# Expert layers on 64-token slots: two slots to a block, fp32r products, and the routing done batch by batch

### Which function is being tuned?

```python
def ffn(x, weight, scale, expert_masks, router_w):      # x: layer-normed tokens
    logits = einsum('bsd,ed->bse', x, router_w)          # E = 32 experts
    probs = softmax(logits); top1_w = max(probs); top1_idx = argmax(probs)
    w_scaled = clip(round(weight / 0.5), -1, 1) * scale[:, None]     # 256 x 256
    for e in range(32):                                   # each token keeps its own expert's row
        y = x @ (w_scaled * expert_masks[e]).T
        out = where(top1_idx == e, y * top1_w, out)
x = x + 0.5 * ffn(layernorm(x))
```

### Which lines change?

- An expert's tokens are padded to slots of 64 rather than 128. A block of 128 gathered rows holds two slots; there are 48 blocks instead of 64 tiles.
- The gathered block is split in two fp32r halves: ScalarE writes the high one, VectorE the remainder. Each slot's 64 columns stand in 128 columns of which the others are zero, so that both slots add into one 128 x 256 result: 2 slots x 2 chunks x 2 halves = 8 fp32r products. The expert matrices are declared fp32r.
- Logits come from TensorE with tokens on the partitions. VectorE chooses for each batch between the normalising of one batch and the next. The ranks are summed by TensorE from the one-hot rows and a running sum of earlier tiles.
- The product of masks and weights moves from GpSimd to VectorE, one eighth per batch, from a double buffer. Loops of GpSimd, VectorE, ScalarE and SyncE are unrolled; the indirect DMAs read their indices in place.

```diff
+        SLOTROWS = 64
+        BLOCKS = (NT * P + E * (SLOTROWS - 1) + P - 1) // P
+        BLOCKS = (BLOCKS + 2 * GR - 1) // (2 * GR) * (2 * GR)
+        NSLOT = BLOCKS * P // SLOTROWS
...
-            def expert_weights(self, pool):
...
+            def expert_weights(self, dve, raw_masks, n):
+                dve.wait_ge(self.masks[n], 16)
+                dve.tensor_tensor(arena[:, n * 2048:(n + 1) * 2048].rearrange("p (e n) -> p e n", e=4),
+                                  raw_masks[:, n % 2, :].rearrange("p (e n) -> p e n", e=4),
+                                  wq[:, :].unsqueeze(1).broadcast_to([P, 4, KC * C]),
+                                  ALU.mult).then_inc(self.experts_ready, 1)
...
# GpSimd
+                    pool.memset(turned[:, :, :, :].bitcast(F32), 0.0).then_inc(zeroed, 1)
...
+                    for n in range(BLOCKS):
+                        if n >= GR:
+                            pool.wait_ge(gatT_psum, n - GR + 1)
+                        pool.indirect_dma_start(gat[:, n % GR, :], None, xn_dram,
+                                                bass.IndirectOffsetOnAxis(ap=src_i[:, n:n + 1], axis=0),
+                                                bounds_check=last_token, oob_is_err=False).then_inc(gathered[n % GR], 16)
# VectorE
+                    def choose(b):
+                        h = b % 2
+                        cols = slice(b * TPB * E, (b + 1) * TPB * E)
+                        dve.wait_ge(logits_psum, b + 1)
+                        lg = te(pb[:, 4 + h, 0:TPB * E])
+                        dve.tensor_reduce(best[:, h, :], lg, AX_X, ALU.max)
+                        dve.drain()
+                        dve.tensor_tensor(te(shifted[:, cols]), lg, best[:, h, :].unsqueeze(2).broadcast_to([P, TPB, E]),
+                                          ALU.subtract).then_inc(logits_read, 1)
+                        dve.drain()
+                        dve.scalar_tensor_tensor(te(cand[:, cols]), te(shifted[:, cols]), 0.0, rev_b, ALU.is_ge, ALU.mult)
+                        dve.drain()
+                        dve.tensor_reduce(rank_of[:, h, :], te(cand[:, cols]), AX_X, ALU.max)
+                        dve.drain()
+                        dve.tensor_tensor(te(onehot[:, cols]), rev_b,
+                                          rank_of[:, h, :].unsqueeze(2).broadcast_to([P, TPB, E]), ALU.is_equal)
+                        dve.drain()
+                        for t in range(b * TPB, (b + 1) * TPB):
+                            dve.tensor_tensor(earlier[:, t + 1, :], earlier[:, t, :], te(onehot)[:, t, :], ALU.add)
+                            last = dve.drain()
+                        last.then_inc(onehot_ready, 1)
...
+                    for b in range(NBATCH):
+                        if b + 2 < NBATCH:
+                            stats_of(b + 2)
+                        if b + 1 < NBATCH:
+                            normalise(b + 1)
+                        choose(b)
+                        if load:
+                            load.expert_weights(dve, raw_masks, b)
...
+                    for t in range(NT):
+                        dve.tensor_scalar(lo_hot[:, t, :], iota_p, lo_f[:, t:t + 1], None, ALU.is_equal)
+                        dve.tensor_scalar(hi_both[:, t, 0, :], iota_p[:, 0:BLOCKS], hi_f[:, t:t + 1], float(t + 1),
+                                          ALU.is_equal, ALU.mult)
+                        dve.tensor_scalar(hi_both[:, t, 1, :], iota_p[:, 0:BLOCKS], hi_f[:, t:t + 1], part_no,
+                                          ALU.is_equal, ALU.mult).then_inc(hots_ready, 1)
...
+                    def low(n):
+                        dve.wait_ge(hi_ready, n + 1)
+                        dve.tensor_tensor(halves(n, 1), block_rows(n), halves(n, 0).bitcast(F32),
+                                          ALU.subtract).then_inc(lo_ready, 1)
+                    low(0)
+                    low(1)
+                    for n in range(BLOCKS):
+                        if n + 2 < BLOCKS:
+                            low(n + 2)
+                        dve.wait_ge(y_psum, n + 1)
...
# TensorE
+                    turn(0)
+                    for b in range(NBATCH):
+                        if b + 1 < NBATCH:
+                            turn(b + 1)
+                        route(b)
+                        if b >= 2:
+                            ranks(b - 2)
...
+                            if n % 2 == 0 and n + 2 < 2 * GR:
+                                turn_block(n + 2)
+                                turn_block(n + 3)
+                            w0 = [pe.snap(fours[n // 2] // E ** (2 * (n % 2) + q) % E * (KC * C)) for q in range(2)]
+                            pe.wait_ge(lo_ready, r * (2 * GR) + (n + 1))
                             pe.wait_ge(y_ready, r * (2 * GR) + (n + 1))
...
+                            for q in range(2):
+                                for k in range(KC):
+                                    for part in range(2):
+                                        at = (q * KC + k) * P
+                                        last = pe.matmul(pb[:, 4 + n % 4, 0:C], turned[:, n % 4, part, at:at + P],
+                                                         arena[:, bass.ds(w0[q] + k * C, C)],
+                                                         start=(q + k + part == 0), stop=(q * k * part == 1))
```

More of the change, by code:

```diff
@@ L29 @@
 E = 32
-NSLOT = 64
 EPS = 1e-5
@@ L258, in __init__, with expert_masks @@
                 self.experts_ready = sem("experts_ready")
-            def expert_weights(self, pool):
[L262 to L266, removed]
+            def expert_masks(self, sp, raw_masks, n):
+                if n >= 2:
+                    sp.wait_ge(self.experts_ready, n - 1)
+                sp.dma_start(raw_masks[:, n % 2, :], ffn_masks[:, n * 2048:(n + 1) * 2048]).then_inc(self.masks[n], 16)
@@ L271, in ffn, with halves, block_rows @@
+        BLOCKS = (NT * P + E * (SLOTROWS - 1) + P - 1) // P
+        BLOCKS = (BLOCKS + 2 * GR - 1) // (2 * GR) * (2 * GR)
+        NSLOT = BLOCKS * P // SLOTROWS
         def ffn(name, load):
-            with Semaphores(name) as sem, ExitStack() as bc:
+            with Semaphores(name) as sem, ExitStack() as tensors, ExitStack() as bc:
                 carve = carver()
+                turned = tensors.enter_context(nc.sbuf_tensor(f"{name}_turned", [P, 4, 2, 5 * P], F32R))
+                def halves(n, part):
+                    return turned[:, n % 4, part, :].rearrange("p (q s) -> p q s", q=2)[:, :, 0:KC * P]\
+                        .rearrange("p q (k m) -> p q k m", k=KC)[:, :, :, 0:SLOTROWS]
+                def block_rows(n):
+                    return pb[:, n % 4, 0:C].rearrange("p (k q m) -> p q k m", k=KC, q=2)
@@ L277, in te @@
                 def te(v):
-                    return v.rearrange("p (t e) -> p t e", t=NT)
-                logits = carve(NT * E)
+                    return v.rearrange("p (t e) -> p t e", e=E)
                 shifted = carve(NT * E)
                 ex = carve(NT * E)
[L283 to L287, removed]
@@ L288, in ffn @@
[L288 to L295 removed]
+                cand = carve(NT * E)
@@ L361, in _ @@
                     pool.drain().then_inc(consts, 1)
-                    def rstd_of(i, h):
-                        pool.wait_ge(mv_ready, i + 1)
+                    for b in range(NBATCH):
+                        h = b % 2
+                        pool.wait_ge(mv_ready, b + 1)
                         pool.tensor_tensor(rstd2[:, h, :], var2[:, h, :], powers[:, 0:TPB],
                                            ALU.pow).then_inc(rstd_ready, 1)
-                    with pool.Fori(0, NBATCH // 2) as r:
-                        for h in range(2):
-                            rstd_of(r * 2 + h, h)
+                    pool.memset(turned[:, :, :, :].bitcast(F32), 0.0).then_inc(zeroed, 1)
@@ L370, in _ @@
                     last_token = pool.to_reg(NT * P - 1)
[L371 to L383, removed]
@@ L385, in _ @@
-                    if load:
-                        load.expert_weights(pool)
-                    pool.wait_ge(src_ready, 1)
[L388 to L396, removed]
+                    last_row = pool.to_reg(BLOCKS * P - 1)
@@ new lines, in _ @@
+                    pool.wait_ge(src_ready, 1)
+                    for h in range(2):
+                        pool.wait_ge(xn_stored[h], 16 * (NBATCH // 2))
+                    for n in range(BLOCKS):
[4 more added lines that the diff above has]
+                                                bounds_check=last_token, oob_is_err=False).then_inc(gathered[n % GR], 16)
@@ new lines, in _ @@
+                    for n in range(GR):
+                        pool.wait_ge(y_stored[n], 16 * (BLOCKS // GR))
+                    for n in range(NT):
+                        if n >= GR:
+                            pool.wait_ge(back_free, n - GR + 1)
+                        pool.indirect_dma_start(gat[:, n % GR, :], None, slots_dram,
```

(173 more changed lines are left out.)

212 lines of the change are left out of this document (64 added, 148 removed).

### What does the profiler show before the change?

The page is one execution under the profiler, slowest core; times in us unless marked ns, Lnnn a source line. Parts: engine busy times, 40 slices in busy tenths (PEclk is TensorE's granted clock), DMA queues, the critical chain, the costliest instruction groups (busy, mean ns, idle before and its releaser), DMA issues.

```text
span 2062.2 us, 31389 instructions
## 1 busy us (share of the span) xinstructions
PE 1656.8 (80%) x9258; PEld 785.0 (38%) x9261; DVE 1427.4 (69%) x4235; ACT 923.1 (45%) x1452; POOL 828.5 (40%) x1225
## 2 busy tenths in 40 slices
PE   3339328997195069999999999999999999999997
PEld 1126314553174024444444433333333344444443
DVE  6763237775732336788888888888787778888874
ACT  1102102222021024555555567767777755555543
POOL 3737632212176524444445522222222244444433
PEclk9659759998598577999999999999999999999978
DMA  8315210002053174444444433344343344444420
GB/s 285 114 42 157 89 38 0 0 0 82 16 158 100 53 92 63 63 64 64 63 64 63 64 59 51 49 63 62 49 63 55 56 64 74 74 74 73 74 43 22
DMA packets 101708, 141.33 MB, mean 69 GB/s; under 512 B 21291, under 2 KB 58936, under 8 KB 100544
## 3 DMA queue, kind: packets, MB, share of 16 engines
q1 hardware_dynamic: 88992, 119.34, 32.0%
q0 software_dynamic: 9216, 16.82, 3.0%
q10 hardware_dynamic: 3360, 3.48, 0.5%
HBM read 41.49 MB, written 29.36 MB: 34 GB/s over the span
## 4 chain that ended last, share of the span: by engine, by line
PE 43%; DVE 11%; issue 4%; ACT 4%; DVEq 2%; SPq 0%; POOL 0%; DMA 0%; POOLq 0%
PE pb L1390 10%; PE pb L1278 9%; PE pb L1345 8%; PE pb L1294 6%; PE pb L1326 4%; PE pb L1311 3%; ACT probs L1198 3%; DVE pb L1428 3%; DVE before_max L1424 2%; DVEq L1435 1%; DVE row_max L1437 1%; DVE stats L1478 1%; DVE x_sb L1472 1%; DVE o_t L1462 1%; PE pb L1359 1%
## 5 line engine op out<-in xcount | busy, mean ns | idle before, releaser
L1198 ACT ACTIVATE probs<-pb 128x1024 f32<-128x1024 f32 (+3 forms) x768 | 620.0, 810 | 399.7 <-PE pb L1278 397.8
L1088 POOL TENSOR_SCALAR_AFFINE_SELECT probs<-probs 128x256 f32<-128x256 f32 x512 | 209.1, 409 | 418.5 <-ACT probs L1198 410.4
L1421 DVE TENSOR_REDUCE row_max<-pb 128x2 f32<-128x1024 f32 x256 | 310.7, 1216 | 79.3 <-PE pb L1294 76.5
L1424 DVE TENSOR_REDUCE before_max<-pb 128x2 f32<-128x256 f32 (+2 forms) x384 | 262.2, 683 | 148.4 <-PE pb L1294 148.3
L1278 PE MATMUL pb<-qst,kst 50*128 50x512 f32 (+3 forms) x1536 | 346.2, 449 | 12.7 <-DMA qst<-shift 6.7
L1390 PE MATMUL pb<-probs,v_aug 128*32 128x512 f32 (+3 forms) x3072 | 340.3, 517 | 0.5 <-DVE turned L1450 0.5
L1278 PEld LDWEIGHTS pb<-qst,kst 50*128 50x128 f32 x1536 | 147.2, 189 | 466.6 <-issue 362.6
L1428 DVE CUSTOM_DVE_ANT_0 pb<-pb,mask_ts 128x128 f32<-128x128 f32 x1024 | 273.1, 309 | 29.9 <-PE pb L1294 29.8
L1294 PE MATMUL pb<-kst,qst 48*128 48x512 f32 (+3 forms) x1536 | 281.1, 364 | 7.6 <-ACT probs L1198 3.1
L1115 POOL TENSOR_TENSOR lo<-proj,hi 128x512 fp32r<-128x512 f32 x96 | 122.0, 1271 | 144.7 <-ACT hi L1228 138.0
L1294 PEld LDWEIGHTS pb<-kst,qst 48*128 48x128 f32 x1536 | 150.0, 192 | 31.7 <-ACT probs L1198 22.5
(11 more groups left out here) (189 smaller groups left out, 2139.1 us busy)
## 6 DMA issues: line engine op xcount, KB each, us to landing
qst<-hi SPq DMA_DIRECT2D x192, 128.0 KB, 4.2
kst<-hi SPq DMA_DIRECT2D x192, 128.0 KB, 4.5
slots_dram<-work SPq DMA_DIRECT2D x128, 128.0 KB, 1.7
qst<-lo SPq DMA_DIRECT2D x96, 128.0 KB, 5.0
kst<-lo SPq DMA_DIRECT2D x96, 128.0 KB, 5.1
xn_dram<-work SPq DMA_DIRECT2D x16, 512.0 KB, 3.3
arena<-in_ffn_masks SPq DMA_DIRECT2D x8, 1024.0 KB, 7.3
qst<-shift SPq DMA_DIRECT2D x384, 4.0 KB
```

What stands on the lines that cost most here:

```text
L1088: pool.affine_select(out=diagonal, in_=diagonal, compare_op=ALU.is_ge, fill=0.0, base=0, pattern=[[0, 2], [1, P]], channel_multiplier=-1). ...
L1198: act.activation(probs[:, u % TPB, 2 * n:2 * n + 2, 0:width], pb[:, bank:bank + 2, 0:width], ACT.Exp, scale=HD ** -0.5).then_inc(unit_exp, 1)
L1421: last = dve.tensor_reduce(row_max[:, g, :, r % 8], pb[:, bank:bank + 2, :], AX_X, ALU.max)
L1424: dve.tensor_reduce(before_max[:, g, :, r % 8], pb[:, bank:bank + 2, 0:t * P], AX_X, ALU.max)
```

### How fast was the old version?

| what | value |
|---|---|
| median of three runs | 2065.88 us |
| the profiled execution's own time | 2063.93 us |
| its span in the profile | 2062.2 us |
| mean granted TensorE clock | 0.901 |
| busy: TensorE / VectorE / ScalarE / GpSimd | 80% / 69% / 45% / 40% of the span |
| first expert layer, 136 to 235 us (expert loop): busy TensorE / VectorE / ScalarE / GpSimd | 80.60 / 29.87 / 24.58 / 67.21 us of 99.00 |
| the same, 69 to 115 us (end of normalising, choice) | 14.33 / 35.64 / 5.76 / 20.46 us of 46.00 |

### What was predicted before the run?

The gather queue was taken to pace the expert loop at 1.3 us a block. Two loops at -27 us, -3 us in gathering back, +17 and +10 us ahead of the loops gave -30 us: 2035 us, between 1998 and 2068.

### What happened to the run time?

New time over old: 1.0081, so slower.

The changed kernel takes 2082.52 us (median of six runs, 2075.55 to 2089.69) against 2064.94 us for the kernel before in the same comparison (six runs): a ratio of 1.0081, 95% interval 1.005 to 1.0112. It is slower, by 17.6 us by the medians.

The account below looks back on a forecast made before the run.

Parts of the forecast that it names:

- how long VectorE waits for its own batch's logits: In the normalising batches ahead of the expert loop: VectorE waits about 2 us per batch, eight batches per layer.
- all that lies ahead of the expert loop: Normalising and choice before the expert loop: net loss about 17 us in the second layer, 10 us in the first.
- The first layer's long stretch: Between the first layer's last applied batches and the choice: 41 us pass in the kernel before, mostly idle.
- The mask product on VectorE: In the first expert layer's batches: the product of masks and weights adds 2.3 us per batch on VectorE.
- the work behind the choice: Behind normalising, ahead of the expert loop: 33 us instead of 44.6 us, since the choice moves into the batch.
- The loop: Expert loop of each layer: 48 blocks at 1.3 us, 62 us and refills, instead of about 90; 25 to 28 us saved.
- The sum: Whole kernel: two loop gains, gathering back and the losses ahead of the loops add to -30 us, 2035 us.
- The rival that was named: Expert loop: eight weight loads don't hide, 1.8 us a block, loops save nothing, about 2085 us; slower had chance 0.08.

### Why was the prediction wrong?

**The step that failed: how long VectorE waits for its own batch's logits.** The prediction saw the wait in VectorE's program order, but put it at about 2 us for each of eight batches, and all that lies ahead of the expert loop at a loss of 17 us in the second layer and 10 us in the first. Measured were 4.41 us for each of seven batches and losses of 39.5 and 25.3 us. In the second layer the wait makes 15 us of the missing 22.5 (7 x 4.41 = 31 us instead of 16). This wait is the main cause of the measured outcome: with the choice moved one batch later in VectorE's program, and nothing else changed, the kernel took 2026.49 us, 0.982 of the kernel before, where the changed kernel is at 1.0081.

The prediction priced the wait as a short latency. It is most of two TensorE stages, transposes of the next batch (1.94 us) and router product of this one (3.46 us), started only while VectorE normalises the next batch. Each engine needs what the other has just finished, so their times add up rather than overlap: a batch takes 10.79 us, and 6.3 us once the choice stands one batch later. The Trainium skill, "PSUM — Partial Sum Buffer", section "Engine vs sequencer instructions", says that VectorE's queue is strict FIFO. The trace agrees: the statistics of a later batch, which need nothing of the logits, stood behind the wait.

**The router product's price was not looked up.** It was four records of 512 columns, 1.90 us, in the kernel before, and is now 16 records of 32 columns, 3.46 us: 0.216 us for each, though only 32 columns are streamed. Each record has its own load of 128 x 128 fp32 weights, and the loads are busy for 3.53 us in the same stretch. That swapping the operand that stands still turned it from a product that streams into one that loads is read from these rows; no run puts the old form back.

**The first layer's long stretch was read as idle.** The prediction took the 41 us between the last applied batches and the choice of the kernel before as mostly idle, room for new work. The trace shows 31.95 us for eight VectorE operations of which four take 1.38 us elsewhere, and only 8.9 us idle. Those eight ran beside seven mask products of GpSimd (31.5 us), and the transposes behind them start every 4.50 us, the length of a product: VectorE was held, not free. In the second layer, without mask products, the same stretch up to the slot counts took 50.5 us instead of 81.4. In the changed kernel the product is off GpSimd and this hold is gone; by these rows that is why the first layer lost less than the second. No run tests this with the rest of the kernel before unchanged.

**The mask product on VectorE: right in size, 2.3 us per batch.** With it back on GpSimd the kernel took 2070.99 us, and the first layer 9 us less; the wait of 4.41 us stayed. It can't be the cause, since the second layer has no mask product and lost most.

**The one-hot rows were taken at the time of the old form.** From the slot counts to the list of source rows the stretch got 2.0 us longer, where the prediction had the work behind the choice 11.6 us shorter (33 us instead of 44.6): 96 narrow operations take 18.2 us against 9.7 for the four wide ones, more than TensorE's hidden products and the shorter sums give back. With the wide form put back alone the kernel took 2070.15 us, 7.2 us less per layer by the timeline.

**From the source rows to the first result 5 us more** in each layer, forecast at none: the owner of each slot is computed for 96 slots instead of 64 (9.0 instead of 6.4 us), and TensorE turns four blocks and reads the round's expert numbers before its first product, which comes 5.9 us after the owners instead of 3.5.

**The loop: a gain, as forecast, but too large in size, and not at the pace that was forecast.** Predicted were 25 to 28 us per layer, measured 18 to 19. The prediction let the gathers set 1.3 us a block; measured is 1.175 us, set by TensorE, because the gathers had run ahead. But the loop before took 84.6 us, not 90, and the breaks between rounds were left out of the difference. At such a break TensorE stands idle for 3.36 us, between the first turned blocks and the expert numbers of the round, where the kernel before has 1.90 us. Two breaks cost about 5 us each: from 186.08 to 198.26 us there are six blocks, which take 7.05 us elsewhere. 48 x 1.175 + 10 = 66.4 us is about what was measured (66.4 and 65.6).

**The sum.** Forecast were 54 us less in the two loops, 3 us less behind them and 27 us more ahead of them, together 30 us less. The two traces show 37 us less, 7.5 us less and 65 us more, together 20 us more.

**The rival that was named, weight loads that don't hide behind short products**, did not come true in the loop (a block takes 1.175 us, not 1.8). The rows of the router product look like it, one stage earlier.

### What carries over to other kernels?

Here, work moved from behind a loop into it paid only when its inputs were one turn older (0.982 instead of 1.0081): place the consumer one iteration later than looks natural when its input has to travel through another engine that waits for this one. Price such a wait from the other engine's rows, all stages from the producer's last operation on, and price an operation in its new shape, not in the old one. Read a long busy row against the same operation elsewhere before calling its stretch idle. An expected gain that arrives in its own stage (18 us per loop) can hide behind a loss in another; cut the layer at landmarks before judging the change.

### What did the runs show of the hardware?

TensorE's clock can fall behind a break in its work, so that the break costs twice. The windows of the changed kernel around a break; columns are window, its length, busy time and count of TensorE, its weight loads, VectorE, ScalarE, GpSimd, then the granted clock, DMA share and GB/s:

```profile
188.00:192.00 4.00, 0.64 (x6) 0.41 (x5) 1.42 (x4) 0.66 (x2) 1.99 (x2) 1.00 0.49 133
192.00:195.50 3.50, 3.50 (x22) 3.50 (x21) 1.19 (x4) 0.66 (x2) 1.99 (x2) 0.61 0.26 80
195.50:199.00 3.50, 3.50 (x29) 3.50 (x28) 2.13 (x6) 1.29 (x4) 2.24 (x3) 0.90 0.48 135
199.00:211.00 12.00, 12.00 (x105) 12.00 (x103) 7.92 (x20) 2.77 (x9) 9.25 (x10) 1.00 0.67 192
```

The break is 3.36 us of idle time, from 188.4 to 191.75 us. The window behind it has a mean of 0.61: TensorE works again for 1 us at 2.4 GHz, then stands at 0.50, the lower level of 1.2 GHz, from 192.8 to 196.1 us. The 16 products that start at 192.16 us take 3.29 us instead of 2.16. Both breaks of a layer do this. In the kernel before, the first break, 1.90 us, left the clock at 1.00:

```profile
162.80:165.50 2.70, 0.99 (x5) 0.71 (x6) 0.04 (x1) 0.60 (x2) 2.09 (x3) 1.00 0.68 202
165.50:169.00 3.50, 3.50 (x21) 3.02 (x20) 1.27 (x3) 1.15 (x3) 2.31 (x4) 1.00 0.39 108
```

That is not the case for all its breaks: the third, 2.03 us idle up to 208.08 us, was followed by 0.50 from 208.7 to 212.0 us, and so was one of 2.06 us in the second layer. So breaks much shorter than 3.36 us can cost the clock too.

VectorE operations can be held while GpSimd works. In the changed kernel with the mask product on GpSimd, four normalising operations took 5.60 us instead of 1.38 and one of 4 columns 3.65 us instead of 0.17, each until GpSimd's product ended; an aggregate of the statistics beside the same product took its usual 0.38 us.

Narrow VectorE operations cost by number, not by elements: 48 columns advance the queue by 0.16 to 0.21 us, 128 columns by 0.20 us, while 4096 columns in one operation take 4.42 us, 0.14 us for 128. The Trainium skill, "VectorE: DVE Perf Modes", section "The TRN2 errata — SBUF-src ops pay a fixed extra latency per instruction", says that many small tiles pay a latency each that one large tile pays once; the trace agrees, with 18.2 us for the narrow form and 8.5 us for the wide one.
